# Moving the next pair's input transposes ahead of this pair's output projection in a scan layer

## What was changed

On TensorE and ScalarE the transposes (`tr`) and the evacuation (`uT0`, `uT1`) leave the top of each pair's body and become a function of their own, with step counters of their own (PT4, AT4). For pair 0 they run ahead of the body. For every later pair they run inside the body of the pair before: on TensorE between the transposes of y (with the feed-forward's down projection) and the output projection, on ScalarE after the last evacuation of yT. The wait for `relu`, which frees bank 0, is now that of the current pair. The loop over pairs 1 to 3 becomes a loop over pairs 1 and 2 and a separate copy for pair 3, on these two engines.

```diff
     "scan_tensor": """
-        tr dt xbc2 xbc0 xbc1 decay z0 z1 G0 G1 xs0 xs1 y0 y1 yT0 yT1 out0 out1""",
+        dt xbc2 xbc0 xbc1 decay z0 z1 G0 G1 xs0 xs1 y0 y1 yT0 yT1 out0 out1""",
...
-            def scan_scalar(p, prev):
-                act.wait_ge(*PE4.after("tr", p))
+            def scan_input(p):
+                act.wait_ge(*PT4.after("tr", p))
                 for k in range(2):
                     nc.scalar.activation(uT4[:, k, :], bank[0][:, k * PW:(k + 1) * PW], ACT.Identity, bias=m_lnb[:, k:k + 1],
-                                         scale=m_lnw[:, k:k + 1]).then_inc(AC4.done(f"uT{k}"), 1)
+                                         scale=m_lnw[:, k:k + 1]).then_inc(AT4.done(f"uT{k}"), 1)
+
+            def scan_scalar(p, prev, nxt):
...
                     nc.scalar.copy(view(yT4[j], "p a b -> p (a b)"), bank[1 + j]).then_inc(AC4.done(f"yT_evac{j}"), 1)
-
-            scan_scalar(0, None)
-            with act.Fori(1, NPAIR) as p:
-                scan_scalar(p, p - 1)
+                if nxt is not None:
+                    scan_input(nxt)
+
+            scan_input(0)
+            scan_scalar(0, None, 1)
+            with act.Fori(1, NPAIR - 1) as p:
+                scan_scalar(p, p - 1, p + 1)
+            scan_scalar(NPAIR - 1, NPAIR - 2, None)
...
-                wait_alone(dve, *PE4.after("tr", p - 1))
+                wait_alone(dve, *PT4.after("tr", p - 1))
...
-            def scan_tensor(p, prev):
+            def scan_input(p):
                 pe.wait_ge(*VN4.after("u1", p))
-                pe.wait_ge(*AC4.after("relu", p - 1))
                 for j in range(2):
                     for k in range(2):
                         last = nc.tensor.transpose(bank[0][:, k * PW + j * P:k * PW + (j + 1) * P], u4[:, j, k * P:(k + 1) * P], ident)
-                last.then_inc(PE4.done("tr"), 1)
-                pe.wait_ge(*AC4.after("uT1", p))
+                last.then_inc(PT4.done("tr"), 1)
+
+            def scan_tensor(p, prev, nxt):
+                pe.wait_ge(*AT4.after("uT1", p))
...
                     if prev is not None:
                         ffn_down(prev, j)
+                if nxt is not None:
+                    pe.wait_ge(*AC4.after("relu", p))
+                    scan_input(nxt)
                 for j in range(2):
                     pe.wait_ge(*AC4.after(f"yT_evac{j}", p))
                     for c in range(4):
                         last = mm(bank[3][:, j * D:(j + 1) * D], yT4[j][:, c, :], m_out[:, c, :], c == 0, c == 3)
                     last.then_inc(PE4.done(f"out{j}"), 1)
 
-            scan_tensor(0, None)
+            scan_input(0)
+            scan_tensor(0, None, 1)
             pe.wait_ge(*ints.sem_value("int2"))
-            with pe.Fori(1, NPAIR) as p:
-                scan_tensor(p, p - 1)
+            with pe.Fori(1, NPAIR - 1) as p:
+                scan_tensor(p, p - 1, p + 1)
+            scan_tensor(NPAIR - 1, NPAIR - 2, None)
```

More of the change, by code:

```diff
@@ L103 @@
         tr""",
+    "scan_transposes_tensor": """
+        tr""",
+    "scan_transposes_scalar": """
+        uT0 uT1""",
     "attn1_transposes_scalar": """
@@ L110 @@
     "scan_tensor": """
-        tr dt xbc2 xbc0 xbc1 decay z0 z1 G0 G1 xs0 xs1 y0 y1 yT0 yT1 out0 out1""",
+        dt xbc2 xbc0 xbc1 decay z0 z1 G0 G1 xs0 xs1 y0 y1 yT0 yT1 out0 out1""",
     "scan_scalar": """
-        uT0 uT1 dt_exp xp2 tap3_4 tap3_5 xp0 tap3_0 tap3_1 xp1 tap3_2 tap3_3 relu decay tanh2 z_tanh0 z_tanh1 tanh0
+        dt_exp xp2 tap3_4 tap3_5 xp0 tap3_0 tap3_1 xp1 tap3_2 tap3_3 relu decay tanh2 z_tanh0 z_tanh1 tanh0
         tanh1 xs_evac0 xs_evac1 square0 yT_evac0 square1 yT_evac1""",
@@ L413, in perceiver_kernel @@
         GN3, GN4, GN5 = (steps(a + "_norm_gpsimd") for a in ("attn1", "scan", "ffn"))
-        PT3, PT5 = (steps(a + "_transposes_tensor") for a in ("attn1", "ffn"))
-        AT3, AT5 = (steps(a + "_transposes_scalar") for a in ("attn1", "ffn"))
+        PT3, PT4, PT5 = (steps(a + "_transposes_tensor") for a in ("attn1", "scan", "ffn"))
+        AT3, AT4, AT5 = (steps(a + "_transposes_scalar") for a in ("attn1", "scan", "ffn"))
         set3 = steps("attn1_setup_vector")
@@ L876, in ffn_up @@
                 nc.scalar.copy(view(h5[:, 2 * n:2 * n + 2, :], "p c t -> p (c t)"), bank[7]).then_inc(AC5.done(f"up{n}"), 1)
-            def scan_scalar(p, prev):
-                act.wait_ge(*PE4.after("tr", p))
+            act.sem_inc(AT4.sem, AT4.round())
+            def scan_input(p):
+                act.wait_ge(*PT4.after("tr", p))
                 for k in range(2):
                     nc.scalar.activation(uT4[:, k, :], bank[0][:, k * PW:(k + 1) * PW], ACT.Identity, bias=m_lnb[:, k:k + 1],
-                                         scale=m_lnw[:, k:k + 1]).then_inc(AC4.done(f"uT{k}"), 1)
+                                         scale=m_lnw[:, k:k + 1]).then_inc(AT4.done(f"uT{k}"), 1)
+            def scan_scalar(p, prev, nxt):
                 act.wait_ge(*VE4.after("dt_abs", p))
@@ L1772, in _ @@
             pe.sem_inc(PT3.sem, PT3.round())
+            pe.sem_inc(PT4.sem, PT4.round())
             pe.sem_inc(PT5.sem, PT5.round())
```

## The program it belongs to

```
# scan block (L1_attn), then feed-forward (L1_ffn)
r   = layernorm(x)
u   = layernorm(r) * ln_w + ln_b
z, xBC, dt = split(u @ in_proj.T)
xBC = silu(causal_conv1d(xBC, 4 taps) + conv_b);  x', B, C = split(xBC)
dt  = softplus(dt + dt_bias)
h_t = h_(t-1) * exp(dt_t * A) + dt_t * x'_t (x) B_t ;  y_t = C_t . h_t + D * x'_t
y   = rmsnorm(y * silu(z)) * norm_w
x   = x + r + y @ out_proj.T
x   = x + (silu(n @ Wg.T) * (n @ Wu.T)) @ Wd.T       # n = layernorm(x)
```

## Baseline

| what | value |
|---|---|
| median of 3 runs | 694.34 us (693.76 to 700.42) |
| profiled execution | 695.76 us, span 694.0 us |
| TensorE matmul busy | 614.6 us, 89% of the span |
| VectorE busy | 375.9 us, 54% |
| ScalarE busy | 229.5 us, 33% |
| GpSimd busy | 64.3 us, 9% |
| chain that ended last | PE 61%, issue 21%, DVE 8%, DMA 3%, POOL 3%, ACT 2% |
| idle of TensorE until line 881 (uT) ended | 4.4 us in 4 waits |
| mean granted TensorE clock | 0.945 |

### Its profile

The page is one execution under the profiler, slowest core; times in us unless marked ns, Lnnn a source line. Parts: engine busy times, 40 slices in busy tenths (PEclk is TensorE's granted clock), DMA queues, the critical chain, the costliest instruction groups (busy, mean ns, idle before and its releaser), DMA issues.

```text
span 694.0 us, 11055 instructions
## 1 busy us (share of the span) xinstructions
PE 614.6 (89%) x3488; PEld 476.0 (69%) x3488; DVE 375.9 (54%) x1031; ACT 229.5 (33%) x553; POOL 64.3 (9%) x79
## 2 busy tenths in 40 slices
PE   4687878789899999979999999999977898999977
PEld 3344545455498998858868868868765787786866
DVE  2247576563321121247828738648567786878822
ACT  1142515244111111024444343333333452725412
POOL 0000010100400100230000002000001111020100
PEclk9689999998999999989999999999987899999989
DMA  9954269970329887135250430520000000000000
GB/s 240 283 136 140 54 190 379 294 233 1 121 93 331 301 296 257 37 125 168 65 165 1 135 94 0 161 68 2 1 0 0 1 1 16 0 0 15 0 16 16
DMA packets 53998, 76.96 MB, mean 111 GB/s; under 512 B 5413, under 2 KB 42630, under 8 KB 53966
## 3 DMA queue, kind: packets, MB, share of 16 engines
q1 hardware_dynamic: 52430, 72.37, 33.5%
q0 software_dynamic: 1536, 4.20, 1.7%
HBM read 68.39 MB, written 8.16 MB: 110 GB/s over the span
## 4 chain that ended last, share of the span: by engine, by line
PE 61%; issue 21%; DVE 8%; DMA 3%; POOL 3%; ACT 2%; POOLq 0%; SPq 0%; DVEq 0%; ACTq 0%
PE ps L1518 55%; PE ps L1841 2%; DMA big<-expert_in 2%; PE ps L1858 2%; PE ps L1531 1%; POOL big L462 1%; DVE big L1460 1%; POOL expert_in L623 1%; DVE big L1477 1%; DVE big L449 1%; DVE big L1377 1%; POOL big L638 1%; ACT big L697 1%; PE ps L1967 1%; DMA big<-in_consts 1%
## 5 line engine op out<-in xcount | busy, mean ns | idle before, releaser
L1518 PE MATMUL ps<-big 128*128 128x256 f32 (+17 forms) x2992 | 568.7, 371 | 30.7 <-ACT big L881 4.4
L1518 PEld LDWEIGHTS ps<-big 128*128 128x128 f32 (+7 forms) x2992 | 417.9, 184 | 144.5 <-issue 58.4
L842 ACT ACTIVATE big<-ps,big 128x257 f32<-128x257 f32 x64 | 30.4, 476 | 82.1 <-DVE big L1317 44.2
L1195 DVE TENSOR_TENSOR big<-big,ps 128x512 f32<-128x512 f32 x16 | 11.0, 688 | 68.4 <-ACT big L798 68.4
L1531 PE MATMUL ps<-big 128*128 128x128 f32 x80 | 16.2, 332 | 30.3 <-DVE big L449 22.8
L462 POOL TENSOR_TENSOR big<-big 128x2 f32<-128x2 f32 x20 | 14.3, 714 | 288.8 <-DVE big L442 284.0
L697 ACT COPY big<-ps 128x512 f32<-128x512 f32 x20 | 11.7, 586 | 75.4 <-PE ps L1531 75.4
L1531 PEld LDWEIGHTS ps<-big 128*128 128x128 f32 x80 | 10.6, 162 | 36.2 <-DVE big L449 26.2
L1312 DVE TENSOR_REDUCE big<-ps 128x1 f32<-128x257 f32 x64 | 27.0, 422 | 14.4 <-PE ps L1518 14.1
L1287 DVE TENSOR_SCALAR big<-ps 64x512 f32<-64x512 f32 x16 | 10.2, 678 | 36.3 <-PE ps L1518 36.3
L1408 DVE SCALAR_TENSOR_TENSOR big<-big 128x256 f32<-128x256 f32 x72 | 29.2, 477 | 0.8 <-ACT big L891 0.8
(11 more groups left out here) (175 smaller groups left out, 504.2 us busy)
## 6 DMA issues: line engine op xcount, KB each, us to landing
big<-in_e_gu SPq DMA_DIRECT2D x16, 1024.0 KB, 7.8
big<-in_ctx_N SPq DMA_DIRECT2D x16, 768.0 KB
big<-in_ctx_T SPq DMA_DIRECT2D x16, 514.0 KB
big<-in_e_dn SPq DMA_DIRECT2D x16, 512.0 KB, 8.9
big<-in_ctx_T SPq DMA_DIRECT2D x16, 257.0 KB
big<-in_ctx_last SPq DMA_DIRECT2D x8, 384.0 KB
expert_in<-big SPq DMA_DIRECT2D x1, 2944.0 KB, 19.3
big<-expert_in SPq DMA_DIRECT2D x16, 128.0 KB, 6.5
```

Of the source, the lines that this page charges most:

```text
L842: nc.scalar.activation(pr3[s % 4], bank[s % 2][:, 0:KEYS], ACT.Exp, bias=nmx3[:, s % 4:s % 4 + 1], accum_out=sm3[:, s % 4:s % 4 + 1]).then ...
L1518: return nc.tensor.matmul(o, l, r, start=first, stop=last)
```

## Expected

TensorE was taken to bound the kernel where the change acts. Two later boundaries winning 1.0 us each, less 0.9 at the first, gave 1.1 us won of 694.3: 693.3 us predicted, between 691.8 and 695.5.

## Measured

The edit hardly moved the run time (+0.45%).

The changed kernel takes 698.83 us (median of 22 runs, 695.24 to 701.53), the kernel before 695.15 us (22 runs). The medians differ by 3.7 us. The ratio, taken over runs in the fast state alone, is 1.0045, with a 95% interval of 1.0029 to 1.0061: 2.0 to 4.2 us slower, outside the predicted range and on the other side of zero.

A forecast was written before the change was run, and what follows sets the result against it.

The forecast's parts named there:

- the price of the wait at the first boundary: Pair 0 to 1, no down projection covering the norm: output projection waits 2.0 us, 1.1 us comes back, 0.9 us lost.
- the gain at the two later ones: Second and third boundary: TensorE's 1.1 us idle before the dt matmuls goes, about 1.0 us won at each.
- the vanished uT wait: TensorE's idle time before the dt matmuls until ScalarE has written uT: 1.1 us, removed by evacuating beside the output projection.
- the residual add: It empties the bank for the projection after dt: 0.88 us after the last out matmul, nearly all hidden by dt's 1.1 us.
- strongest way to slower: Later boundaries' slack goes, the wait for u exceeds the gain, first boundary's idle holds the clock low: some 3 us, 697 us.
- half microsecond of slack at the later boundaries: u done at 580.79 us, the feed-forward's down records end at about 581.3, so TensorE does not wait for u.
- The first half of that step: At the later boundaries u is ready when the down projection ends, by half a microsecond, so the 1.1 us idle goes.
- the extra copy of the pair's program: Peeled last pair adds code to two engines; no cost seen in the peeled pieces of the other engines.

## Review

### Why the prediction was wrong

The prediction was 693.3 us, 1.1 us won: 1.0 at each of two later boundaries, 0.9 lost at the first. Measured were about 3 us lost (698.83 against 695.15 us, ratio 1.0045, interval 1.0029 to 1.0061). Two steps failed: the price of the wait at the first boundary, and the gain at the two later ones.

**The main cause: at the boundary from pair 0 to pair 1, TensorE now stands 2.1 us for u before work that it could have done, and its half clock lasts longer.** Pair 0 runs with no feed-forward beside it, so nothing fills TensorE between the transposes of y and the moved transposes. From the first transpose of y to the next pair's decay matmul that boundary took 16.05 us before and 19.60 us after, and 16.71 us in the changed kernel with the old order put back at this boundary alone. The changed order at this boundary alone measured 698.04 us (1.0043, interval 1.0017 to 1.0068). The whole change with u of pair 1 normalized earlier, so that the wait vanishes, measured 694.36 us (0.9987, interval 0.9953 to 1.0021) and 16.12 us for the boundary. The changed order at the first boundary is thus enough for the loss, and the wait for u is needed for it.

**The wait itself was forecast rightly, its price was not.** The prediction had 2.0 us for the wait, less 1.1 us that the vanished uT wait gives back. The wait measured 2.10 us. The 1.1 us did not come back: in their place TensorE waits 0.36 us for the residual add, which the prediction had nearly hidden behind dt, and 0.76 us for VectorE's `steps`. Idle time in the stretch, beside 0.66 us that both kernels have, went from 1.11 to 2.10 + 0.36 + 0.76 = 3.22 us, 2.1 us more. The other 1.4 us of the 3.55 are the clock, which the sum left out. The prediction named the clock in its strongest way to slower (697 us), but let it come only with a lost half microsecond of slack at the later boundaries; that slack held, at 0.41 us, and the clock cost came all the same.

The share of the full clock granted to TensorE, microsecond by microsecond (columns: window, its length, busy us and instructions of PE, of PEld, which is TensorE's weight load, of DVE, ACT and POOL, then the clock; the last two are DMA), in the kernel before:

```profile
541.00:542.00 1.00, 1.00 (x4) 0.81 (x3) 0.87 (x4) 0.00 (x0) 0.87 (x2) 0.50 0.00 0
542.00:543.00 1.00, 1.00 (x4) 0.79 (x4) 0.73 (x2) 0.00 (x0) 0.00 (x0) 0.55 0.00 0
543.00:544.00 1.00, 1.00 (x6) 0.89 (x5) 0.00 (x0) 0.00 (x0) 0.00 (x0) 1.00 0.00 0
```

and in the changed kernel, whose whole boundary lies 1.7 us earlier:

```profile
538.00:539.00 1.00, 0.15 (x1) 0.00 (x0) 0.31 (x3) 0.59 (x1) 0.68 (x1) 0.50 0.00 0
539.00:540.00 1.00, 0.00 (x0) 0.00 (x0) 0.64 (x2) 0.00 (x0) 1.00 (x2) 0.50 0.00 0
...
544.00:545.00 1.00, 1.00 (x4) 0.73 (x4) 0.00 (x0) 0.00 (x0) 0.00 (x0) 0.50 0.00 0
545.00:546.00 1.00, 1.00 (x4) 0.82 (x3) 0.00 (x0) 0.00 (x0) 0.00 (x0) 0.53 0.00 0
546.00:547.00 1.00, 1.00 (x8) 0.86 (x6) 0.00 (x0) 0.00 (x0) 0.00 (x0) 1.00 0.00 0
```

Both enter the boundary at half clock (0.50, 1.2 GHz). In the kernel before, the full clock (2.4 GHz) is back at 542.9, 3.1 us after the last transpose of y ended (539.84). In the changed kernel it is back at 545.9, 7.8 us after it (538.14), with the idle 2.1 us in between. With the wait removed it is 3.1 us again (540.55 to 543.7). Work at half clock after the transposes of y is 3.1 us before and 1.09 + 4.6 us after; half of the 2.6 us difference, 1.3 us, is what it costs, and that with the 2.1 us of idle time makes up the 3.55 us within 0.15.

The Trainium skill, in "TensorE: Matmul & The Clock Gate", section "What's actually happening", says that the throttled state is the default and that activity releases it; this trace agrees, with 0.50 held through the idle time and the work behind it until 545.9.

Not all of this difference is shown to come from the wait. In the profile of the kernel with the old order put back at the first boundary alone, the full clock came back 4.4 us after the last transpose of y (540.79 to 545.2), with no wait for u:

```profile
544.00:545.00 1.00, 1.00 (x4) 0.82 (x3) 0.00 (x0) 0.00 (x0) 0.00 (x0) 0.50 0.00 0
545.00:546.00 1.00, 1.00 (x6) 0.86 (x5) 0.00 (x0) 0.00 (x0) 0.00 (x0) 0.91 0.00 0
```

In that profile, as in both that have the wait, the clock had fallen to half about 20.2 us after the stage's first transposes; in the other four it fell 21.4 to 21.7 us after them (kernel before: 507.65 to 529.24). Why is open. Against that profile, whose boundary took 16.71 us, the changed order costs 2.9 us at the first boundary: 2.1 of idle time and about 0.7 of clock. So the price of the clock lies between 0.7 and 1.4 us.

**The step that failed at the later boundaries: "about 1.0 us is won at the second and the third boundary".** The first half of that step held: u was ready before the transposes at the second (582.74 against 584.63 us; 581.67 against 582.08 in a run where the clock did not fall in that pair, close to the half microsecond of the prediction), no wait for it shows there or at the third, and the uT wait went. But the prediction followed TensorE only as far as the x/B/C projection. The work behind it, the decay matmul, needs `steps`. In VectorE's program the chain that makes `steps` stands behind the residual add, so behind the last output projection, and at the second boundary that chain had no slack. In the kernel before:

```profile
592.25 0.69 DVE L1441 TENSOR_TENSOR big<-big 128x512 f32<-128x512 f32 x1
...
593.00 1.55 PE L1518 MATMUL ps<-big 128*128 128x512 f32 x3
```

`steps` ended at 592.94 and the decay matmul began at 593.00, with no idle time shown. TensorE's wait for uT ran beside a VectorE path of the same length. At the third boundary the slack was 0.46 us (`steps` ended at 633.97):

```profile
633.28 0.69 DVE L1441 TENSOR_TENSOR big<-big 128x512 f32<-128x512 f32 x1
...
634.43 1.02 PE L1518 MATMUL ps<-big 128*128 128x512 f32 x2
```

The second boundary's path is 7.95 us from the residual add to the end of `steps` before (584.99 to 592.94) and 7.94 us after (588.87 to 596.81). With TensorE's wait gone, the decay matmul waits 1.11 us for `steps` at the second boundary and 0.74 at the third. As the moved transposes also push the output projection, and with it the add, back by about 0.45 us, the second boundary comes out at 18.39 us where the clock did not fall (17.94 before). The third comes out at 17.97; before, it would be 17.9 without a fall (an estimate: 19.32 less the 1.4 us that two groups of matmuls at half clock took longer than in the pair before, 1.12 and 3.74 us against 0.66 and 2.77). That is 0.45 and about 0 us lost and nothing won; the third boundary's slack of 0.46 us took up the delay. That VectorE's chain sets this end was shown by starting its dt part earlier, on the kernel with the old order back at the first boundary: the two later boundaries became 0.62 us shorter each. The time of that run (695.29 us, 1.0011) shows no gain over the same kernel without it (694.87 us, 1.0011): the same move added a wait of 0.50 us at the first boundary, and what is left is under what the times resolve.

**What held.** The prediction put the extra copy of the pair's program at nothing, and no cost of it shows: split and copied, but in the old order, the stage took 186.2 us in its profile against 186.4, and the first two boundaries 15.98 and 17.95 us against 16.05 and 17.94. The measured ratio of that kernel, 1.0029 with an interval of 0.9996 to 1.0061, does not exclude a cost; three others with the same copy, each with another change besides, measured 1.0011, 1.0011 and 0.9987, which speaks against one.

The sum by the stretches is 2.9 to 3.55 at the first boundary, 0.45 at the second and about 0 at the third: 3.3 to 4.0 us, inside the measured 2.0 to 4.2. The two profiles themselves agree less closely. The whole scan stage took 192.0 us in the changed kernel's against 186.4, as that run had one fall of the clock more and began the stage at half clock, and the work ahead of the stage, which the change leaves alone, took 2.4 us less.

### What to carry to other kernels

An idle time of the busiest engine is worth what the next join leaves of it: before counting it as won, follow the other engine's path to the next place where the two meet, and look how long before that its last product was ready (here 0.06 us). When work is moved ahead of a fixed queue's other work, check its input at each place where the loop runs, the first round above all: what covers it in the steady state may be missing there. A wait that TensorE takes at half clock can cost more than its length, since the work behind it may stay slow for longer: here 2.1 us of wait cost 0.7 to 1.4 us more.

### What the runs showed of the hardware that was not expected

A 2.1 us idle time, taken when the clock was already at half, held off the full clock by 3.4 to 4.7 us: it came back 7.8 us after the last transpose of y in both kernels that share the wait, and 2.9 to 4.4 us after it in the five without it. In the pairs after the first TensorE also fell to half clock at times, behind an idle time of no more than 1.45 us; the profile of the kernel before shows one such fall, that of the changed kernel two, each at a cost of about 1.4 us. Whether the change makes these falls more frequent stays open, as there is one profile of each kernel: the four with the changed order at the later boundaries show two, three, one and one, the three with the old order there one, one and two.
